# Unread products of TensorE in two waits of an attention layer, and more identity turns in front of its first stage

## The chip, the cores and the metric

The kernel runs on one core of a Trainium2 chip. The metric is device time in microseconds (us). Three runs of the kernel before gave 446.71, 447.01 and 447.96 us; the median is 447.01 us.

## The reference, cut to what matters

The layer takes x of 2048 rows and 256 columns (f32), normalises each row, and adds two branches to x: attention with 16 query heads and 4 key/value groups of 16 elements each, and a feed-forward branch with ternary weights.

```python
xn = _layernorm(x, axis=-1)
# attention
q = (xn @ Wq + bq)...; k = (xn @ Wk + bk)...; v = (xn @ Wv + bv)...
q_hat = q / (norm(q) + EPS);  k_hat = k / (norm(k) + EPS)
q_r = apply_rope(q_hat * alpha * sqrt(hd));  k_r = apply_rope(k_hat)
scores = einsum('bhtd,bhsd->bhts', q_r, k_r) / sqrt(hd)      # causal mask
y = einsum('bhts,bhsd->bhtd', softmax(scores), v) @ Wo + bo
# feed-forward
gu = xn @ ternary(w_gate_up).T;  h = silu(gate) * up
z = rms_norm(h) @ ternary(w_proj).T
out = x + y + z
```

## The kernel before, in words

The 2048 rows are 16 blocks of 128, and four blocks make a chunk of 512 rows. The work has three stages.

**Stage x.** VectorE computes the statistics of chunk 0 (`statistics`, line 576) and writes its normalised rows (line 797); GpSimd writes those of the other chunks (line 421). TensorE turns them, two blocks at a time (`x_turn`, line 914), ScalarE copies the turned blocks out (lines 501 and 502), and TensorE forms q, k and v (`qkv_block`, line 920) and adds the bias (line 923). ScalarE copies each result to `qkv` (line 506). Before the first `x_turn` TensorE turns an identity matrix `WARM[0]` = 22 times into a bank of PSUM that nobody reads (`keep_warm`, line 932), and once more `WARM[1]` = 12 times after the fourth block.

**Attention.** VectorE, helped by GpSimd, normalises and rotates q and k of a chunk (`squares`, `rope_a`, `rope_b`, `rope_c`, lines 626 to 670) and splits them into 16-bit parts in `qs`. TensorE then turns `qs` (`turn`, line 965 for the keys, line 969 for the four query blocks), and the turned blocks are copied out of PSUM into `stacks`, some by VectorE (line 304) and some by ScalarE (lines 301 and 304). After that come the steps of the chunk. A step is 128 keys against up to 512 query rows of four heads: TensorE makes the scores in two halves (S, line 1036), ScalarE takes the exponential of each half (line 528), GpSimd masks the diagonal squares of the steps that have one (line 457), and TensorE multiplies by the values (V, line 1053). The V of a step is issued two steps after its S (`LAG`). Chunk 0 has 16 steps, in four passes of 4, and every one of them has a masked square; chunk 1 has four passes of 8, of which the last 4 are masked.

**Feed-forward.** Products with the ternary weights (lines 1099 and 1115).

The order of TensorE in attention is written out by `attention_plan` as a list of entries: T (turn one group of a chunk), R (all turns of the chunk are copied out; a branch, not taken here, stands behind it at line 1021), S, V, O (output projection), M and W. For chunk 0 the plan is T for the query blocks 1, 2 and 3, then for the keys (k = 0), then for query block 4, then R, then the steps. Entries S, T and O take turns on three pairs of PSUM banks (`SLOT`), and an entry waits until the third one before it has been read (`FREED`). So the fourth turn of a chunk, that of the keys, waits for the copy of the first turned block. Banks 6 and 7 hold the sums of V in turn, one pass in bank 6 and the next in bank 7, and VectorE copies them out at the end of each pass (line 861, `acc_out`).

VectorE's own order around chunk 0 is: rotation and split of chunk 0, then `squares(1)` (lines 635 and 636), then its copies of turned blocks of chunk 0 (line 304), then `rope_a(1)` and `rope_b(1)` (lines 641 to 653, 321, 325, 327), then the copy of the first sum (line 861).

For chunk 1 the first two turns stand after step 15's S and the other three after the last V of chunk 0, and R(1) and the steps of chunk 1 follow. TensorE's entry R has two waits of its own, for VectorE's and for ScalarE's copies (lines 1018 and 1020).

Of the kernel before, what the change touches and what calls it, by code (L numbers as in the profile page):

```python
# [7 lines left out]
RATIO = HEADS // GROUPS  # L8
# [3 lines left out]
CH = 512  # L12
# [18 lines left out]
GU_PIECES = (2 * F // 128) * C // WPIECE  # L31
O_STEP = [7, 9, 7]
PIECE_PASS = [(2, 0), (2, 1), (2, 2)] + [(3, 0)] * 3 + [(3, 1)] * 3 + [(3, 2)] * 3
WARM = [22, 12]
BOUND_OK = 40.0
TURN_AHEAD = [[1], [], [2, 3], [4], [5], [6], [7], []]
POOL_BLOCKS = [1, 0, 0, 0]
UNITS = [1, 2, 3, 0, 4]
# [48 lines left out]
def layer_kernel(nc, x_d, wq_d, bq_d, wk_d, bk_d, wv_d, bv_d, wo_d, bo_d, alpha_d, wgu_d, wp_d,  # L87
# [14 lines left out]
    with ctx:  # L102
        def sb(name, shape, dt):
            return ctx.enter_context(nc.sbuf_tensor(name, shape, dt))

        def sem(name):
            return ctx.enter_context(nc.semaphore(name))
# [3 lines left out]
        xh = sb("xh", [128, 2, T], f16)  # L111
# [43 lines left out]
        identh = sb("identh", [128, 128], f16)  # L155
# [32 lines left out]
        pp = ctx.enter_context(nc.psum_tensor("pp", [128, 8, 512], f32))  # L188

        def pair(slot):  # L190
            return pp[:, 2 * slot:2 * slot + 2, :]
# [4 lines left out]
        def pairh(slot):  # L196
            return pair(slot).rearrange("p b t -> p (b t)").bitcast(f16)
# [31 lines left out]
        acc_out = sem("acc_out")  # L229
# [674 lines left out]
        def _(pe):  # L904
            mm = nc.tensor.matmul

            def x_turn(pb, dst):
                if 2 * pb < BPC:
                    pe.wait_ge(xn_dve, 2 * pb + 2)
                else:  # L910
                    pe.wait_ge(xn_ready, 2 * pb + 2 - BPC)
                for a in range(2):
                    for b in range(2):
                        ins = nc.tensor.transpose(dst[:, (2 * a + b) * BLK:(2 * a + b + 1) * BLK],
                                                  xn[:, 2 * pb + b, 128 * a:128 * (a + 1)], identf[:, :])
                ins.then_inc(xT_psum, 1)
# [5 lines left out]
            def qkv_bias(dst):  # L922
                mm(dst, bsel[0:65, :], brow[0:65, :], start=False, stop=True).then_inc(qkv_psum, 1)  # L923

            def qkv_bank(b):
                return pp[:, 2 + b % 4, 0:QKV]

            pe.wait_ge(const_ready, 1)
            def keep_warm(n):

                for _ in range(n):
                    nc.tensor.transpose(pp[:, 7, 0:BLK], identf[:, :], identf[:, :])

            keep_warm(WARM[0])
            x_turn(0, pp[:, 0, :])
            pe.wait_ge(wqkv_in, 48)
            for pb in range(PAIRS):
# [11 lines left out]
                if pb == 1:  # L949

                    pe.wait_ge(bias_ready, 1)
                    for b in range(4):
                        qkv_bias(qkv_bank(b))
                    keep_warm(WARM[1])

# [3 lines left out]
            def turn(c, k, dst):  # L959
                two = 2 * ROWS  # L960
                if k == 0:
                    for n in range(BPC):
                        for g in range(GROUPS):
                            col = ROWS * (HEADS + 2 * g)
                            ins = nc.tensor.transpose(dst[:, BLK * (GROUPS * n + g):BLK * (GROUPS * n + g + 1)],  # L965
                                                      qs_rows[:, n, col:col + two], identh[:, :])
                else:
                    for u in range(HEADS // 2):
                        ins = nc.tensor.transpose(dst[:, BLK * u:BLK * (u + 1)], qs_rows[:, k - 1, two * u:two * (u + 1)],  # L969
                                                  identh[:, :])  # L970
                return ins

            def row_scores(c):

                base = c * HEADS * BPC
                for h, tb in [(h, tb) for h in range(HEADS) for tb in range(BPC)]:
                    rows = slice(64 * (h % 2), 64 * (h % 2) + SPLIT)
                    width = CH * c + BLK * (tb + 1)
                    pe.wait_ge(rm_done, base + BPC * h + tb + 1)
                    for k in range(0, width, 512):  # L980
                        w = min(512, width - k)
                        ins = mm(pp[:, k // 512, 0:w], qst[rows, c % 2, h // 2, BLK * tb:BLK * (tb + 1)],
                                 kst[rows, h // RATIO, k:k + w], start=True, stop=True)
                    ins.then_inc(rm_scores, 1)
                pe.wait_ge(rm_written, base + HEADS * BPC)
                for tb in range(BPC):
                    if tb:
                        pe.wait_ge(rm_turned_out, BPC * c + tb)
                    turn(c, tb + 1, pairh(2)).then_inc(rm_turned, 1)
                pe.wait_ge(rm_turned_out, BPC * (c + 1))  # L990
# [13 lines left out]

            pe.wait_ge(xh_ready, PAIRS)
            pe.wait_ge(qkv_ready, 2 * PAIRS)
            for e in plan:
                kind = e[0]
                if kind in "TOWM":
                    if FREED[e]:  # L1010
                        pe.wait_ge(*FREED[e])
                if kind == "T":
                    _, c, k = e
                    pe.wait_ge(stack_ready, 2 * c + (1 if 0 < k < BPC else 2))
                    turn(c, k, pairh(SLOT[e])).then_inc(turned, 1)
                elif kind == "R":
                    c = e[1]
                    pe.wait_ge(turned_out, sum(e not in BY_ACT for e in plan if e[0] == "T" and e[1] <= c))
                    if c < 2:
                        pe.wait_ge(turned_out_act, 2 * (c + 1))  # L1020
                    with nc.tensor.If(big > 0):
                        if c:
                            n0 = min(n for n, st in enumerate(steps) if st[0] == c)
                            pe.wait_ge(probs_ready, 2 * n0)
                        row_scores(c)
                elif kind == "S":
                    n = e[1]
                    c, i, s = steps[n]
                    off = offset(n)
                    for p in range(2):  # L1030
                        u = ("S", n, p)
                        if FREED[u]:
                            pe.wait_ge(*FREED[u])
                        for j in range(2):
                            rows = slice(64 * j, 64 * j + 64)
                            ins = mm(pair(SLOT[u])[:, j, off:CH], kst[rows, i, BLK * s:BLK * (s + 1)],  # L1036
                                     qst[rows, c % 2, RATIO // 2 * i + p, off:CH], start=True, stop=True)
                        ins.then_inc(scores_ready, 1)
                elif kind == "V":
                    n = e[1]  # L1040
                    c, i, s = steps[n]
                    off = offset(n)
                    if s == 0:
                        if i == 0:
                            pe.wait_ge(v_ready, c + 1)
                        if RATIO * c + i >= 2:
                            pe.wait_ge(acc_out, RATIO * c + i - 1)
                    if n in MASKED:
                        pe.wait_ge(masked, MASKED[n])
                    else:  # L1050
                        pe.wait_ge(probs_ready, 2 * n + 2)
                    for r in range(RATIO):
                        ins = mm(acc(i)[32 * r:32 * r + 32, off:CH], vst[:, s, i, :], probs_v[:, n % PRING, r, off:CH],  # L1053
                                 start=s == 0, stop=n == LASTV[(c, i)])
                    ins.then_inc(values_done, 1)
                elif kind == "O":
                    out_projection(e[1], pair(SLOT[e]))
                elif kind == "M":
                    pe.wait_ge(maxima_ready, 1)
                    mm(pair(SLOT[e])[:, 0, 0:128], ra[:, 0:128], identf[:, :], start=True, stop=True).then_inc(maxima_psum, 1)  # L1060
                elif kind == "W":
                    u = e[1]
                    pe.wait_ge(w_quant, NPIECE)
                    dst = pair16(SLOT[e])
                    for k in range(16):
                        if u < 2:
                            a, r = divmod(k, 8)
                            col = (8 * u + r) * C + 128 * a
                        else:
                            ht, dt = divmod(k, 2)  # L1070
                            col = 2 * F // 128 * C + dt * F + 128 * ht
                        ins = nc.tensor.transpose(dst[:, 128 * k:128 * (k + 1)], wq[:, col:col + 128], identb[:, :])  # L1072
                    ins.then_inc(w_turned, 1)
# [87 lines left out]
```

## Time and profile before

| | us |
|---|---|
| median of three runs | 447.01 |
| profiled execution, its own time | 446.48 |
| its span, first to last instruction | 444.60 |
| TensorE busy | 395.0 (89%) |
| ScalarE busy | 334.2 (75%) |
| VectorE busy | 279.9 (63%) |
| GpSimd busy | 153.1 (34%) |

The profile is of one execution. Its span is 1.88 us shorter than its own time, and its own time is 0.53 us under the median of the runs. "PE" is TensorE's products, "PEld" its weight loads, DVE is VectorE, ACT ScalarE, POOL GpSimd. [...] Starts are in us from the first instruction.

### The profile page before, as it was taken

The page shows a single profiled execution, that of the slowest core. Times are in us where ns is not written, and L with a number is a line of the kernel's source. Part 1 is how long each engine was busy: PE and PEld are TensorE (multiplying, and loading weights), DVE is VectorE, ACT ScalarE, POOL GpSimd, SP SyncE. Part 2 cuts the span into 40 slices and gives each one's busy share as a digit, 9 for nine tenths or more (in the row PEclk, how much of TensorE's full clock was granted, in tenths as well). Part 3 has the DMA queues.
Part 4 walks back from the last instruction along what each step waited for, and adds up shares of the span by engine and source line. Part 5 has one row for each costly group of instructions (what it writes and reads, how often), then busy time and mean ns, then how long its engine had stood idle before and what let it go on. Part 6 is the DMA issues. An engine that isn't in the chain of part 4 may idle for free.

```text
span 444.6 us, 7614 instructions
## 1 busy us (share of the span) xinstructions
PE 395.0 (89%) x2916; PEld 156.4 (35%) x2916; DVE 279.9 (63%) x558; ACT 334.2 (75%) x456; POOL 153.1 (34%) x216
## 2 busy tenths in 40 slices
PE   4799588798889998899988989989899899999995
PEld 3465312332222241122221321211223366566664
DVE  3999685728925419993154589867223585766665
ACT  1165378678988969899969799999998655656561
POOL 4576076960322023402020060110201345555452
PEclk9699769799999999999999999999999999999999
DMA  6500001100100000110000011110000000101011
GB/s 212 114 1 0 2 3 59 38 2 1 47 19 9 26 1 0 49 54 19 25 4 24 25 49 50 46 63 10 25 0 1 26 0 1 48 1 49 1 47 49
DMA packets 15563, 13.37 MB, mean 30 GB/s; under 512 B 6048, under 2 KB 12960, under 8 KB 15520
## 3 DMA queue, kind: packets, MB, share of 16 engines
q1 hardware_dynamic: 14272, 12.20, 8.6%
q10 hardware_dynamic: 1248, 0.59, 0.5%
q8 instruction: 28, 0.46, 0.4%
q14 instruction: 15, 0.12, 0.1%
HBM read 6.50 MB, written 2.10 MB: 19 GB/s over the span
## 4 chain that ended last, share of the span: by engine, by line
PE 39%; ACT 32%; issue 14%; DVE 11%; POOL 2%; DMA 1%; POOLq 0%; DVEq 0%; ACTq 0%
ACT probs L528 31%; PE pp L1099 12%; PE pp L1053 10%; PE pp L1036 5%; PE pp L1115 5%; PE pp L1000 3%; POOL probs L457 1%; DMA x<-in_L_attn_x_dram 1%; DVE stats L576 1%; PE pp L965 1%; ACT stacks L301 1%; PE pp L1082 1%; PE pp L1072 1%; DVE probs L797 1%; PE pp L969 1%
## 5 line engine op out<-in xcount | busy, mean ns | idle before, releaser
L528 ACT ACTIVATE probs<-pp 128x1024 f32<-128x1024 f32 (+3 forms) x320 | 256.9, 968 | 30.4 <-PE pp L1036 30.0
L1053 PE MATMUL pp<-probs,vst 128*32 128x512 f32 (+3 forms) x1280 | 153.0, 550 | 3.2 <-POOL probs L457 2.1
L457 POOL TENSOR_SCALAR_AFFINE_SELECT probs<-probs 128x256 f32<-128x256 f32 x128 | 61.3, 492 | 222.9 <-ACT probs L528 221.1
L1036 PE MATMUL pp<-stacks 64*128 64x512 f16 (+3 forms) x640 | 107.3, 364 | 26.8 <-ACT probs L528 12.7
L1036 PEld LDWEIGHTS pp<-stacks 64*128 64x128 f16 x640 | 26.9, 94 | 163.3 <-ACT probs L528 135.7
L480 POOL TENSOR_TENSOR probs<-probs 128x512 f32<-128x512 f32 x28 | 42.7, 1525 | 35.7 <-ACT probs L549 35.6
L1099 PE MATMUL pp<-xh,qkv 128*128 128x512 f16 x128 | 48.5, 379 | 1.4 <-DVE probs L890 1.4
L1099 PE MATMUL pp<-xl,qkv 128*128 128x512 f16 x128 | 48.5, 379 | 0.0
L540 ACT ACTIVATE probs<-pp 128x512 f32<-128x512 f32 x32 | 19.1, 597 | 30.3 <-PE pp L1099 30.1
L1053 PEld LDWEIGHTS pp<-probs,vst 128*32 128x32 f32 x1280 | 25.7, 108 | 44.0 <-issue 28.6
L890 DVE TENSOR_TENSOR probs<-probs,pp 128x512 f32<-128x512 f32 x32 | 21.9, 685 | 20.3 <-ACT probs L540 17.4
L861 DVE COPY yraw<-pp 128x512 f32<-128x512 f32 x16 | 11.0, 690 | 34.1 <-PE pp L1053 34.1
L1115 PE MATMUL pp<-qkv,stacks 128*128 128x256 bf16 x256 | 32.5, 273 | 0.0
L734 DVE RECIPROCAL yden<-yden 128x512 f32<-128x512 f32 (+1 forms) x9 | 26.9, 2989 | 7.5 <-DMA yden<-yraw 7.5
L1115 PEld LDWEIGHTS pp<-qkv,stacks 128*128 128x128 f16 x256 | 25.1, 98 | 8.6
L920 PE MATMUL pp<-wqkv,xT 128*128 128x384 f32 x64 | 24.8, 520 | 0.2 <-ACT xT L501 0.2
L895 DVE TENSOR_TENSOR stacks<-probs,stacks 128x512 f16<-128x512 f32 x32 | 24.8, 775 | 0.1
L304 DVE COPY stacks<-pp 128x1024 f16<-128x1024 f16 x14 | 9.6, 690 | 23.7 <-PE pp L969 22.6
L546 ACT CAST stacks<-probs 128x512 f16<-128x512 f32 x32 | 19.6, 611 | 3.8 <-DVE probs L890 3.8
L833 DVE TENSOR_TENSOR x<-pp,x 128x1024 f32<-128x1024 f32 x3 | 3.7, 1224 | 26.5 <-PE pp L1000 26.5
L549 ACT ACTIVATE probs<-probs 128x512 f32<-128x512 f32 x32 | 20.2, 630 | 0.0
L506 ACT COPY qkv<-pp 128x384 f32<-128x384 f32 x16 | 7.4, 482 | 14.9 <-PE pp L923 14.9
(147 smaller groups left out, 392.4 us busy)
## 6 DMA issues: line engine op xcount, KB each, us to landing
x<-in_L_attn_x_dram SPq DMA_DIRECT2D x4, 512.0 KB, 9.6
w<-in_L_ffn_w_gate_up_dram SPq DMA_DIRECT2D x8, 256.0 KB, 2.7
ynum<-yraw SPq DMA_DIRECT2D x16, 128.0 KB, 2.7
yden<-yraw SPq DMA_DIRECT2D x16, 128.0 KB, 2.8
out_dram<-x SPq DMA_DIRECT2D x3, 512.0 KB, 3.0
w<-in_L_ffn_w_proj_dram SPq DMA_DIRECT2D x4, 256.0 KB, 3.3
out_dram<-x SPq DMA_DIRECT2D x4, 128.0 KB, 1.8
wqkv<-in_L_attn_Wq_dram ACTq DMA_DIRECT2D x1, 256.0 KB, 8.9
```

What stands on the lines that cost most here:

```text
L457: nc.gpsimd.affine_select(out=v, in_=v, compare_op=ALU.is_ge, fill=0.0, base=0, pattern=[[0, 2], [1, BLK]], channel_multiplier=-1).then_in ...
L480: nc.gpsimd.tensor_tensor(ssum[:, c % 2, :], ssum[:, c % 2, :], sq[:, n % 2, :], ALU.add).then_inc(ssum_ready, 1)
L528: nc.scalar.activation(probs_v[:, n % PRING, 2 * p:2 * p + 2, off:CH], pair(SLOT[("S", n, p)])[:, :, off:CH], ACT.Exp, scale=exp_scale).th ...
L549: nc.scalar.activation(sq[:, m % 2, :], hbuf[:, m % 3, :], ACT.Square).then_inc(sq_ready, 1)
L734: link(nc.vector.reciprocal(den, den))
L890: nc.vector.tensor_tensor(hbuf[:, n % 3, :], silu[:, n % 2, :], pp[:, 2 * (n % 2) + 1, :], ALU.mult).then_inc(h_ready, 1)
L895: nc.vector.tensor_tensor(hparts[:, m % HR, 1, :], hbuf[:, m % 3, :], hparts[:, m % HR, 0, :], ALU.subtract).then_inc(lo_ready, 1)
L920: mm(dst, xT[:, a, BLK * b:BLK * (b + 1)], wqkv[:, a, :], start=a == 0, stop=False)
L1036: ins = mm(pair(SLOT[u])[:, j, off:CH], kst[rows, i, BLK * s:BLK * (s + 1)], qst[rows, c % 2, RATIO // 2 * i + p, off:CH], start=True, sto ...
L1053: ins = mm(acc(i)[32 * r:32 * r + 32, off:CH], vst[:, s, i, :], probs_v[:, n % PRING, r, off:CH], start=s == 0, stop=n == LASTV[(c, i)])
L1099: ins = mm(pp[:, 2 * (n % 2) + half, :], wguT[:, a, F * half + 128 * ht:F * half + 128 * (ht + 1)], part[:, a, CH * c:CH * (c + 1)], start ...
L1115: ins = mm(pp[:, 4 + tb, 0:C], hparts[:, n % HR, k, BLK * tb:BLK * (tb + 1)], wpT[:, ht, :], start=ht == 0 and k == 0, stop=ht == NHT - 1 ...
```

## The change

It has three parts, all of them in what TensorE is told to do.

1. `WARM[0]` goes from 22 to 36: there are 14 more identity turns in front of the first `x_turn`.
2. A helper `keep_busy(n, bank)` issues n products of 128 rows by 512 columns (16-bit operands `identh` and the first 512 columns of `xh`) into bank 6 or 7, where nothing reads them. Eight are issued in chunk 0 right after the turn of query block 3, that is in front of the turn of the keys.
3. The same helper runs at R: five products in chunk 0, seven in chunk 1, each in front of R's waits. Those of chunk 1 go to bank 6 and wait until the sum of the third pass has been copied out.

```diff
-WARM = [22, 12]
+WARM = [36, 12]
+BUSY_T, BUSY_R = 8, [5, 7]
...
             pe.wait_ge(xh_ready, PAIRS)
             pe.wait_ge(qkv_ready, 2 * PAIRS)
+
+            def keep_busy(n, bank):
+
+                for _ in range(n):
+                    mm(pp[:, bank, :], identh[:, :], xh[:, 0, 0:CH], start=True, stop=True)
+
             for e in plan:
...
                     turn(c, k, pairh(SLOT[e])).then_inc(turned, 1)
+                    if c == 0 and k == UNITS[2]:
+                        keep_busy(BUSY_T, 7)
                 elif kind == "R":
                     c = e[1]
+                    if c == 0:
+                        keep_busy(BUSY_R[0], 7)
+                    elif c == 1:
+                        pe.wait_ge(acc_out, RATIO - 1)
+                        keep_busy(BUSY_R[1], 6)
                     pe.wait_ge(turned_out, sum(e not in BY_ACT for e in plan if e[0] == "T" and e[1] <= c))
```

## Rows read from the trace of the kernel before

**Rows 1.** The page: TensorE's granted clock in 40 slices of 11.1 us

```profile
PEclk9699769799999999999999999999999999999999
```

**Rows 2.** Half-microsecond stretches with a clock change: length, busy (count) per engine, PEclk

```profile
50.00:50.50 0.50, 0.50 (x7) 0.50 (x8) 0.50 (x1) 0.00 (x0) 0.00 (x0) 0.65 0.00 0
63.50:64.00 0.50, 0.50 (x8) 0.13 (x4) 0.47 (x2) 0.50 (x1) 0.43 (x1) 0.69 0.00 0
84.00:84.50 0.50, 0.27 (x2) 0.12 (x4) 0.50 (x1) 0.00 (x0) 0.50 (x2) 0.79 0.00 0
91.00:91.50 0.50, 0.50 (x6) 0.16 (x8) 0.50 (x1) 0.50 (x1) 0.23 (x1) 0.89 0.05 16
```

**Rows 3.** Timeline of stage x: start, length, instructions, idle before

```profile
4.97 4.66 PE L932 MATMUL pp<-identf 128*128 128x128 f32 x22 [4.97 <-POOL vst L402]
13.74 2.09 PE L914 MATMUL pp<-identf,probs 128*128 128x128 f32 x8 [4.11 <-DVE probs L797]
23.36 1.48 PE L932 MATMUL pp<-identf 128*128 128x128 f32 x12
23.08 1.63 ACT L506 COPY qkv<-pp 128x384 f32<-128x384 f32 x4 [6.13 <-PE pp L923]
```

**Rows 4.** The chain of waits from stage x to the steps: start, length

```profile
25.93 1.63 DVE rb L626 x2
...
49.24 0.70 DVE stacks L304
...
49.99 1.79 PE pp L965 x16
51.80 1.87 ACT stacks L301
53.67 0.57 issue
...
54.89 2.65 ACT probs L528 x3
```

**Rows 5.** Timeline of the turns of chunk 0 and of chunk 1

```profile
46.07 1.50 PE L969 MATMUL pp<-identh,qs 128*128 128x128 f16 x24 [0.61 <-issue]
80.65 1.06 PE L965 MATMUL pp<-identh,qs 128*128 128x128 f16 x16
84.23 1.45 PE L1036 MATMUL pp<-stacks 64*128 64x512 f16 x6 [2.08 <-ACT stacks L301]
```

**Rows 6.** Timeline of the feed-forward: two of its 128x512 products, back to back

```profile
350.06 0.38 PE L1099 MATMUL pp<-xl,qkv 128*128 128x512 f16 x1
350.27 0.38 PE L1099 MATMUL pp<-xh,qkv 128*128 128x512 f16 x1
```

**Rows 7.** Timeline of the exponentials: where passes and chunk 1 begin

```profile
62.26 4.33 ACT L528 ACTIVATE probs<-pp 128x1024 f32<-128x1024 f32 x6 [1.42 <-PE pp L1036]
68.09 4.90 ACT L528 ACTIVATE probs<-pp 128x1024 f32<-128x1024 f32 x8 [0.51 <-PE pp L1036]
84.93 5.61 ACT L528 ACTIVATE probs<-pp 128x1024 f32<-128x1024 f32 x6 [1.32 <-PE pp L1036]
90.96 5.67 ACT L528 ACTIVATE probs<-pp 128x1024 f32<-128x1024 f32 x7 [0.42 <-PE pp L1036]
```

**Rows 8.** Timeline of two masks, of VectorE beside the second, and of V

```profile
57.60 0.41 POOL L457 TENSOR_SCALAR_AFFINE_SELECT probs<-probs 128x256 f32<-128x256 f32 x1 [0.27 <-ACT probs L528]
64.27 1.28 POOL L457 TENSOR_SCALAR_AFFINE_SELECT probs<-probs 128x256 f32<-128x256 f32 x1 [0.33 <-ACT probs L528]
63.70 1.57 DVE L327 TENSOR_TENSOR ra<-ra,rb 128x1280 f32<-128x1280 f32 x1
65.60 1.06 PE L1053 MATMUL pp<-probs,vst 128*32 128x512 f32 x8 [0.36 <-POOL probs L457]
88.38 1.93 PE L1053 MATMUL pp<-probs,vst 128*32 128x512 f32 x8
```

**Rows 9.** The stretch of chunk 1 in which S alone runs

```profile
84.23:88.38 4.15, 3.20 (x12) 0.59 (x13) 4.12 (x3) 3.45 (x4) 4.15 (x3) 0.51 0.02 4
```

## The prediction

> **What bounds the kernel now.** I read the page's line of the clock first [rows 1]: it dips in three places within the first 92 us and is full from there on. The change can act on these places alone, so the question is what each is worth. The first dip is in the second slice, 11 to 22 us. Half-microsecond stretches date the others [rows 2]: the clock falls at 50.15, rises at 63.8, falls at 84.3 and rises at 91.1. Ahead of each fall TensorE stood waiting: nothing ran from 9.63 to 13.74 [rows 3], nothing from 47.57 to 49.99 [rows 5, 4], nothing for 2.08 us before 84.23 [rows 5].
>
> Then the chain of waits [rows 4]. Through stage x it is VectorE's. The first time TensorE stands on it is 49.99: VectorE copies the first turned block out (49.24 to 49.94), which frees the banks for the keys' turn, TensorE turns the keys (1.79), ScalarE copies them (1.87), R's branch takes 0.57, and S is under way at 54.24 and gives the first exponential at 54.89. From there the chain alternates between ScalarE, TensorE and the masks.
>
> **Part 1, 14 more turns.** The 22 turns take 4.66 us, 0.21 each, while the 12 later ones at full clock take 1.48, 0.12 each [rows 3]. So the full PEclk that the page gives for the first slice is no reading of a full clock: most of these turns ran at half. If all 36 ran so, they would end at 4.97 + 36 x 0.21 = 12.6; the first x turn starts at 13.74, when VectorE's rows are there [rows 3]. They delay nothing; the margin is 1.1 us. Do they gain? The idle time in front of x shrinks from 4.11 us to between 1.1 and 2.4 (if the extra ones run at 0.12 they end at 11.3), so the first four blocks of q, k and v may be done at full clock, up to 2 us earlier. But their copies end by 24.71 [rows 3], and VectorE comes to them at 25.93 [rows 4]: 1.2 us are to spare already. The end of stage x may come 0.5 us earlier, and TensorE's first turns of chunk 0 with it, but VectorE is at other work until it copies the first of them at 49.24. I take 0. Bounds: 0, and a gain of 0.5.
>
> **Part 2, eight products in front of the keys' turn.** Two products of this shape start 0.21 us apart at full clock [rows 6]; their length of 0.38 contains the time to drain, which overlaps. Eight take 1.7 us, from the end of the first three turns at 47.57 [rows 5] to 49.3. The keys' turn can't start before 49.94 [rows 4], so they are hidden, with 0.6 us to spare. If the clock holds, the keys' 16 turns take 1.06, as those at 80.65 [rows 5], and not 1.79 [rows 4]. From these ends the gain on the chain is 0.7; I write 0.71, since ScalarE now starts 1.81 after 49.99 and would start 1.10 after it. The eight turns behind them save half as much again, 0.36, so VectorE copies the last block and begins on chunk 1 about 1.07 us earlier.
>
> **Part 3 at R of chunk 0, five products.** They start at about 51.5 and end at 52.6; ScalarE's copy ends at 52.96 (49.99 + 1.10 + 1.87), so they too are hidden. At half clock (0.43 each, twice the 0.21) they would end at 54.8, behind turns that end near 52.6, and past the 54.24 at which S starts now: that cover is gone if part 2 fails, and it costs 0.5 us. With the clock held the first exponential comes 0.50 us after its S starts (the idle 0.51 before a pass at full clock [rows 7]), and not 0.65 [rows 4]: 0.15 less. So the first exponential starts 0.86 us earlier, at 54.03.
>
> **What then is late in chunk 0.** The first pass takes 7.37 us from exponential to exponential (54.89 to 62.26), the second 5.83, one at full clock 5.41 (4.90 and its idle 0.51) [rows 4, 7]. If TensorE's clock were all that matters, holding it would give 0.86 + 1.96 + 0.42 = 3.24 us. I don't believe it. Every step of chunk 0 waits for a mask, and the masks run beside VectorE's rotation of chunk 1. One mask takes 0.41 where it is undisturbed and 1.28 beside line 327, and the V at 65.60 waited for that one; it ended at 65.55, 0.28 after line 327 did (63.70 + 1.57 = 65.27) [rows 8]. VectorE's chain is 1.07 us earlier in the changed kernel, no more. So this V starts at about 64.5 whatever TensorE does, and the gain up to there is 1.07, that is 0.2 on top of the 0.86. Bounds for this term: 0, and 3.24 - 0.86 = 2.38.
>
> [...]
>
> **Part 3 at R of chunk 1, seven products.** From 82.15 they take 1.5 us, to 83.7, and S starts at 84.23 behind ScalarE's copy and the branch [rows 5]. Hidden, with 0.5 to spare; the sum they wait for was copied out two passes back. The exponential comes 0.70 after its S (84.93 [rows 7] less 84.23) and would come after 0.50: a gain of 0.2. The other price of the low clock here is ScalarE's idle 0.42 before 90.96 [rows 7], after a V of 1.93 where one at full clock takes 1.06 [rows 8]. It goes if the clock holds to 91. But between the two lies a stretch in which S alone runs and ScalarE sets the pace [rows 9]: TensorE shows 3.20 us of work in 4.15 at half clock, so some 1.6 to 2 at full. That is thin, and the change puts nothing there. Bounds for this term: a gain of 0.42, and a loss of 0.9 for each step that would run at half clock where S and V are dense (V 1.93 and, from 1.45 for three halves [rows 5], S 0.9 make 2.8 a step, against 5.61 / 3 = 1.87 for its exponentials). I take a gain of 0.1, near the row of 0.42 but with that doubt in it.
>
> **The sum** against the profiled execution's own time of 446.48: 0 + 0.71 + 0.15 + 0.2 + 0.2 + 0.1 = 1.36, which gives 445.1. The runs' median is 0.53 higher; from 447.01 the same step gives 445.7, my forecast. One doubt goes with it: one trace can't show whether the clock falls at the same place in every run. Where the keys' turn already runs at full clock, the 0.71 isn't there to be gained.
>
> **The rivals.**
> (A) All of it: the clock holds through both chunks and the masks bind less than I say. For it: the clock is full from 91 us on, though TensorE waits there now and then. Against: rows 8. The gain is 3.24 + 0.62 = 3.9 at most, or 2.0 if it gets half: 443.1 to 445.0.
> (B) Held across the waits only, with little to gain: the 0.71 is missing in most runs, and the low clock comes back where S alone runs. That leaves 0.1 to 0.8 us, 446.2 to 446.9. For it: the thin stretch [rows 9]. Against: the chain does show the keys' turn at half clock.
> (C) Slower: the fall is only postponed, from a place where ScalarE sets the pace to one where TensorE does, the V at 88.38 and the steps behind it. The clock was low for 6.8 us in chunk 1 [rows 2], of which 4.15 lay on the S-only stretch and cost next to nothing. If all 6.8 lie on dense steps, they are 2.4 steps at 0.9, 2.2 us, against 0.42 now: 1.8 lost. Less the 1.06 of chunk 0 and 0.2, that is 0.5 slower, 447.5. If in chunk 0 too the 13.7 us of low clock move behind the start of V, they cover 1.9 first passes at 1.96, 3.6 us against 2.4 now, 1.2 more: 448.7. It decides from the point where the low clock costs 1.3 us more than it did.
> (D) The change doesn't do what it says: the clock falls in spite of the products, and the five of them at half clock cost 0.5: 447.5. I count it with (C).
>
> **How the numbers follow.** Forecast 0.50 (its own range 445.1 to 446.1), A 0.13, B 0.27, C and D 0.10. A measurement of this kernel tells about 0.3%, 1.34 us, from no change. The forecast sits on that bound: of its 0.50 I count 0.30 as faster, 0.20 as the same. With A that makes faster 0.43; B and a part of C make the same 0.49; slower 0.08. The range leaves out the better half of A and the worse end of C: 444.4 to 447.4.
>
> **What would show it right or wrong.** Right: no dip of the clock in the second slice; the keys' 16 turns in about 1.1 us; the first exponential of chunk 0 at 54.0; that of the third pass (68.09 now) at 66.9 to 67.2; a mask of 1.2 us or more that ends just behind line 325 or 327. Wrong on chunk 0: a third pass that starts before 66.5. Wrong on the products: an S that waits for them at either R. (C) would show as a low clock while V at 1.9 us follow each other and ScalarE idles between exponentials.

## The result, and the profile after

The changed kernel takes 449.61 us (median of 6 runs, 448.91 to 450.12). The kernel before, run beside it, takes 447.29 (6 runs, 446.71 to 447.96). The ratio is 1.0048, with an interval of 1.0033 to 1.0062: slower, by about 2.2 us, where 445.7 was forecast. The profiled execution of after took 448.92 us with a span of 447.2; before it was 446.48 and 444.6, so the two traces differ by 2.6 us of span. From R on, TensorE's lines are 14 higher now: S is line 1050, V 1067, the branch at R 1035.

The clock first, as in [rows 1], TensorE's granted clock in tenths of full speed (9 is 90% or more):

```profile
PEclk9999979889999899999998999999999999999999
```

The dip in the second slice is gone and the mean of the granted clock over the span rose from 0.967 to 0.977, in a slower kernel. So the lost time isn't more time at low clock. That the 14 turns took the dip away isn't shown: E2 and E3 below have the same 36 turns, and their traces show the low clock from 15.2 to 18.6 and from 15.6 to 19.0 us (before: 12.6 to 19.4). The view of short stretches, as in [rows 2], dates the two new small dips:

```profile
146.50:147.00 0.50, 0.50 (x10) 0.16 (x8) 0.00 (x0) 0.50 (x1) 0.00 (x0) 0.93 0.00 0
150.00:150.50 0.50, 0.50 (x6) 0.14 (x8) 0.00 (x0) 0.50 (x2) 0.00 (x0) 0.66 0.00 0
235.50:236.00 0.50, 0.50 (x8) 0.12 (x4) 0.00 (x0) 0.50 (x2) 0.00 (x0) 0.67 0.00 0
239.00:239.50 0.50, 0.50 (x8) 0.00 (x0) 0.00 (x0) 0.50 (x2) 0.00 (x0) 0.91 0.70 262
```

The clock falls at 146.9 and at 235.7, that is 0.9 and 1.3 us after TensorE had stood for 2.24 and 1.80 us (to 146.00 and 234.39, in the timeline below); the falls of before at 50.15 and 84.3 came 0.16 and 0.07 us behind such a wait. The chain of waits of after at chunk 1, to be held against the rows of chunk 1 in [rows 5]:

```profile
78.67 0.89 PE pp L966 x16
79.57 0.45 PE pp L970 x8
80.01 1.51 PE pp L1012 x7
81.52 3.84 issue
85.36 0.54 PE pp L1050 x2
86.00 0.80 ACT probs L529
```

The seven products end at 81.52, and then TensorE stands for 3.84 us on "issue", that is on nothing that the profile shows as a releaser. ScalarE's copy of the keys, which S waited for before (2.08 idle, released by `stacks`), had ended by 81.47. The timeline says so, and it has two more such rows, at R of chunk 2 and of chunk 3:

```profile
79.60 1.87 ACT L302 COPY stacks<-pp 128x2048 f16<-128x2048 f16 x1 [1.22 <-PE pp L966]
85.36 1.38 PE L1050 MATMUL pp<-stacks 64*128 64x512 f16 x6 [3.84 <-issue]
146.00 0.61 PE L1050 MATMUL pp<-stacks 64*128 64x512 f16 x4 [2.24 <-issue]
234.39 0.61 PE L1050 MATMUL pp<-stacks 64*128 64x512 f16 x4 [1.80 <-issue]
```

The third of these is no news of the change: the timeline of before has it too, at 231.86. It also has a small one behind R of chunk 2, inside a V:

```profile
144.73 0.63 PE L1053 MATMUL pp<-probs,vst 128*32 128x256 f32 x6 [0.95 <-issue]
231.86 0.60 PE L1036 MATMUL pp<-stacks 64*128 64x512 f16 x4 [1.80 <-issue]
```

What stands at each of these places is R's branch, the one that is not meant to do anything here: the part behind it (`row_scores`) is jumped over. The records of TensorE's sequencer give its length:

```
branch at R of chunk      0            1            2             3
before: start, us    53.82 0.37   83.77 0.41   141.13 0.51   228.49 3.32
after:  start, us    52.07 0.37   81.63 3.69   142.19 3.75   231.06 3.29
```

At R of chunks 1 and 2 it went from 0.41 and 0.51 to 3.69 and 3.75. How the 2.5 us came together can be read from the exponentials (start in after less start in before): the first of chunk 0 is 1.96 earlier (52.93 against 54.89, [rows 4]), of which 1.04 is there already at VectorE's first copy (48.20 against 49.24, [rows 4]); its third pass is 2.14 earlier (65.95 against 68.09, [rows 7]); the first of chunk 1 is 1.07 later (86.00 against 84.93), so R(1) took 3.2 us; the first of chunk 2 is 3.37 later, so R(2) took 2.3; of these 0.83 come back since the idle 0.95 at 144.73 is gone; and it stays at 2.53 to the end. The 1.04 is of that execution and not of the change: VectorE's first normalised rows start at 11.25 against 11.74, and in E6 below, with the same instructions of TensorE up to there, its first copy starts at 49.22, as before.

The timeline of chunk 0 in after shows what the prediction was about:

```profile
4.96 6.78 PE L933 MATMUL pp<-identf 128*128 128x128 f32 x36 [4.96 <-POOL vst L403]
48.95 1.07 PE L966 MATMUL pp<-identh,qs 128*128 128x128 f16 x16 [1.64 <-DVE stacks L305]
52.49 0.77 PE L1050 MATMUL pp<-stacks 64*128 64x512 f16 x6 [0.96 <-ACT stacks L302]
52.93 4.33 ACT L529 ACTIVATE probs<-pp 128x1024 f32<-128x1024 f32 x6 [1.01 <-PE pp L1050]
60.30 4.33 ACT L529 ACTIVATE probs<-pp 128x1024 f32<-128x1024 f32 x6 [1.42 <-PE pp L1050]
65.95 4.90 ACT L529 ACTIVATE probs<-pp 128x1024 f32<-128x1024 f32 x8 [0.51 <-PE pp L1050]
```

The keys' turn takes 1.07 and not 1.79, and the first exponential comes 4.73 after VectorE's first copy and not 5.65. The mechanism of chunk 0 is there. The loss is elsewhere.

### The profile page after: what moved, and what is told of

Its sections match the earlier page's. It is cut to its first block, busy times and chain, and to the rows that moved or that the text cites. A ratio compares the mean times of both kernels' runs of the same rounds, so it can differ in the third digit from the quotient of the medians.

```text
span 447.2 us, 7682 instructions
## 1 busy us (share of the span) xinstructions
PE 398.4 (89%) x2950; PEld 157.6 (35%) x2950; DVE 279.1 (62%) x558; ACT 334.2 (75%) x456; POOL 152.8 (34%) x216
## 4 chain that ended last, share of the span: by engine, by line
PE 40%; ACT 30%; issue 14%; DVE 11%; POOL 2%; DMA 1%; POOLq 0%; DVEq 0%; ACTq 0%
ACT probs L529 29%; PE pp L1113 11%; PE pp L1067 11%; PE pp L1050 6%; PE pp L1129 5%; PE pp L1001 3%; POOL probs L458 1%; DMA x<-in_L_attn_x_dram 1%; DVE stats L577 1%; PE pp L966 1%; PE pp L1096 1%; PE pp L970 1%; PE pp L1086 1%; DVE nvb L569 1%; DVE nva L568 1%
## 5 line engine op out<-in xcount | busy, mean ns | idle before, releaser
L921 PE MATMUL pp<-wqkv,xT 128*128 128x384 f32 x64 | 22.8, 486 | 0.0
L1113 PEld LDWEIGHTS pp<-xh,qkv 128*128 128x128 bf16 x128 | 12.7, 99 | 14.1 <-DVE probs L891 1.9
```

Of the source, the lines that this page charges most:

```text
L921: mm(dst, xT[:, a, BLK * b:BLK * (b + 1)], wqkv[:, a, :], start=a == 0, stop=False)
L1113: ins = mm(pp[:, 2 * (n % 2) + half, :], wguT[:, a, F * half + 128 * ht:F * half + 128 * (ht + 1)], part[:, a, CH * c:CH * (c + 1)], start ...
```

## The theory, and what stands against it

**Theory: the code moved.** The page of the profile lists a queue by the name of instruction. In after it reads as follows (before: 28 packets, 0.46 MB):

```profile
q8 instruction: 29, 0.48, 0.5%
```

**Rival 1: the products.** The seven, or their new wait for `acc_out`, hold up R of chunk 1, and chunk 2 is disturbed by what follows. **Rival 2: the clock** has moved to where it costs (rival C of the prediction).

## The experiments

Ratios are against runs of the kernel before on the same chips; its median beside E1 to E4 was 446.86, beside E5 to E8 447.24, beside E9 to E11 445.93. All the figures are in the table behind E11.

**E1: the kernel before, with code that never runs.** Nothing is added that executes; the part jumped over in chunk 0 is 34 products longer.

```diff
+DEAD = 34
...
+                        if c == 0:
+                            for _ in range(DEAD):
+                                mm(pp[:, 7, :], identh[:, :], xh[:, 0, 0:CH], start=True, stop=True)
```

> The kernel before with 34 products inside the body of chunk 0's branch, which is never taken: nothing that runs is added, but TensorE's code behind it lies 68 instructions further on, as in the changed kernel. [...] Then R(1) and R(2) take 3.7 us each here, as in the changed kernel (0.41 and 0.51 before), and the median is 4 to 5 us above the kernel before, with chunk 0 unchanged. Rival (the products in TensorE's queue ahead of the branch, or its clock, make the branch slow): nothing such is in this kernel, so it takes the time of the kernel before within 0.3%, and both branches take 0.5 us.

Measured: 449.66 against 446.86, ratio 1.0055 (1.0034 to 1.0076). The branches at R of chunks 1 and 2 take 3.29 and 3.61. From the chain of waits of this kernel, behind the same copy by ScalarE:

```profile
81.46 1.87 ACT stacks L302
83.34 3.49 issue
86.82 0.63 PE pp L1040 x2
```

So 68 instructions that are never executed are enough for a loss as large as that of the change. Rival 1 isn't needed for it, nor rival 2: the products, the added turns and the wait aren't in this kernel. The size was expected at 4 to 5 us and is 2.8 by the medians; the profiled execution, the slowest of the six, is 4.7 us of span over before's.

**E2: the changed kernel, with 84 such products in the same place**, which moves the three later branches, R(1), R(2) and R(3), 168 instructions further.

> [...] Theory (code loading): both branches take 0.4 to 0.5 us instead of 3.7, R(3) keeps its 3.3, and the median falls by 4.5 us against the changed kernel, to about 445.3 (0.3 to 0.5% under the kernel before): what is left is the gain of the products. Rival (the products or the clock make the branches slow): no change, 449.6.

Measured: 446.71 (12 runs), ratio 0.9991 (0.9971 to 1.0011), where after has 1.0048. R of chunk 1 takes 0.42 with its seven products and its wait in place, and S waits there for ScalarE's copy alone (0.57). That clears rival 1. The median is 1.4 us above the 445.3 that was expected. What was not expected: the branch of chunk 0, whose own position is that of after, now takes 3.78, since its target moved on; and chunk 2's takes 2.30. Adding dead code buys one branch and sells another.

**E3: part 1 alone**, 36 turns, no products.

```diff
-WARM = [22, 12]
+WARM = [36, 12]
```

> Part 1 alone: 36 turns in front of x, 22 before; no unread products. The code moves by 28 instructions. Theory (code loading): by the positions, R(2) becomes slow (3.7 us) and R(1) stays at 0.4; chunk 2 starts 2.3 us later, 0.9 of it is made up within four steps, and the median is 1.3 to 1.6 us above the kernel before. Rival (part 1 is free, as the prediction said, and the slow branches come from parts 2 and 3): within 0.3 us of the kernel before.

Measured: 449.13, ratio 1.0056 (1.0035 to 1.0075). The turns end early enough and the first exponential of chunk 0 is 0.09 us from before's, so on the chain they are worth nothing. But they are 28 instructions, and R of chunk 2 takes 3.79 with them, R of chunk 3 4.90 instead of 3.32: an addition that hides fully where it runs comes with a loss of half a per cent. The loss is 2.3 us where 1.3 to 1.6 were expected, and not all of it is branches. The profiled execution (451.68, 5.3 us of span over before's) lost 1.5 at chunk 2, 1.6 at R of chunk 3, and 1.1 each in the first passes of chunks 1 and 3, where the clock was low from 87.2 to 94.1 and from 237.4 to 244.3.

```profile
4.97 5.96 PE L932 MATMUL pp<-identf 128*128 128x128 f32 x36 [4.97 <-POOL vst L402]
13.74 0.66 PE L914 MATMUL pp<-identf,probs 128*128 128x128 f32 x4 [2.81 <-DVE probs L797]
```

The first pass of chunk 1 in this kernel, to be held against [rows 7]:

```profile
84.90 5.61 ACT L528 ACTIVATE probs<-pp 128x1024 f32<-128x1024 f32 x6 [1.02 <-PE pp L1036]
88.35 1.93 PE L1053 MATMUL pp<-probs,vst 128*32 128x512 f32 x8
91.18 1.94 PE L1053 MATMUL pp<-probs,vst 128*32 128x512 f32 x8
93.76 4.99 ACT L528 ACTIVATE probs<-pp 128x1024 f32<-128x1024 f32 x8 [0.90 <-PE pp L1036]
102.91 5.61 ACT L528 ACTIVATE probs<-pp 128x1024 f32<-128x1024 f32 x6 [4.15 <-PE pp L1036]
```

From first exponential to second pass it takes 18.01 us, against 16.92 before. The low clock lasts 6.8 us in both, but here it begins 2.3 us into the pass and in before 0.6 us ahead of it. So it lies on the steps in which S and V follow each other, V at 1.9 us and ScalarE idle between exponentials: the signs that the prediction gave for its rival C.

**E4: parts 2 and 3 alone**, 40 instructions more than before.

```diff
-WARM = [36, 12]
+WARM = [22, 12]
```

> [...]
```diff
+HINTED, HINT_BACK = [1, 2, 3], 8
...
+            hint_at = {plan.index(("R", c)) - HINT_BACK: c for c in HINTED}
+            for at, e in enumerate(plan):
+                if at in hint_at:
+                    hints[hint_at[at]] = pe.mark_branch_hint_location()
...
-                    with nc.tensor.If(big > 0):
+                    branch = pe.br_eq(big, 0, on_true=f"rm_next_{c}", on_false=f"rm_body_{c}")
+                    if c in hints:
+                        branch.branch_hint(hints[c])
+                    with nc.body(f"rm_body_{c}"):
```

> [...] Code loading: R(1) and R(2) stay at 0.4 to 0.5 us, R(3) falls from 3.3 to about 0.5, chunk 3 starts up to 2.8 us earlier, and the median is 1.5 to 2.8 us under the kernel before. [...]

> The changed kernel with the same three hints: all that it adds runs, the code lies where it lies in the changed kernel. Code loading: R(1), R(2) and R(3) take 0.4 to 0.5 us in place of 3.7, 3.8 and 3.3, and the median is 5 to 7 us under the changed kernel, 1.1 to 1.9 us under e5, which is what the products are worth. Rival (the change costs time by itself): it stays above e5.

> The 8, 5 and 7 products without the 14 more turns, with the three hints. If part 1 is worth nothing on the chain, as the prediction said, it takes the time of e6 within 0.5 us. Rival (the earlier full clock in stage x is worth something): 0.5 to 1 us more than e6.

> The 8 and 5 products of chunk 0 alone (no seven products at R of chunk 1, 22 turns), with the three hints. The prediction put 1.06 us on chunk 0 and 0.3 on chunk 1: the first exponential of chunk 0 0.9 us earlier than in e5, that of chunk 1 1.1 earlier, chunk 1 as long as in e5, and the median 0.3 us above e7. Rival (holding the clock through chunk 1's wait is worth more, as e4's trace hints, where chunk 1 gained 0.5 by its second pass): the median 0.5 to 0.9 us above e7.

Measured: E5 445.63, ratio 0.9968 (0.9947 to 0.9988). R of chunk 3 still takes 3.27, the hint did nothing there. The kernel is faster all the same: the idle 0.95 behind R of chunk 2 isn't in its trace, which gives 0.83 of the 1.2 us that it has gained when chunk 3 begins. E6 441.86, ratio 0.9881 (0.9855 to 0.9908): all four branches take 0.33 to 0.52. It is the fastest kernel of the study, and more than the expected 5 to 7 us under after (7.75); under E5 it is by 3.8 where 1.1 to 1.9 were expected, since E5 kept its slow branch. E7 443.37, 0.9915 (0.9884 to 0.9946). E8 444.95, 0.9957 (0.9939 to 0.9975), with 2.94 at R of chunk 3. E7 was expected within 0.5 us of E6 and is 1.5 above it by the medians; the intervals overlap, and the traces show 0.5 of it, in the first pass of chunk 1, where E7's clock fell (16.91 against 16.39). What the 14 turns are worth with quick branches stays open. E8 was expected 0.3 above E7 and is 1.6 above; its trace loses 1.5 at R of chunk 3 and 0.5 up to chunk 2, so it doesn't price the seven products. In E6, E7 and E8 the clock held through the first pass of chunk 0, which no other kernel showed, and there the masks take over. The hints aren't shown to be the cause of that: the first of them stands at 77.6 us, and up to the branch of chunk 0 E6 has after's instructions and E7 and E8 have E4's, whose clocks fell at 54.8 and 57.2 instead of 65. E6's timeline of the second pass, to be held against [rows 8, 7]:

```profile
62.58 1.57 DVE L329 TENSOR_TENSOR ra<-ra,rb 128x1280 f32<-128x1280 f32 x1
57.36 8.51 POOL L459 TENSOR_SCALAR_AFFINE_SELECT probs<-probs 128x256 f32<-128x256 f32 x11 [0.20 <-ACT probs L530]
64.48 1.42 PE L1077 MATMUL pp<-probs,vst 128*32 128x512 f32 x8 [1.40 <-POOL probs L459]
66.15 1.50 PE L1077 MATMUL pp<-probs,vst 128*32 128x384 f32 x8
66.22 0.66 ACT L530 ACTIVATE probs<-pp 128x256 f32<-128x256 f32 x2 [1.80 <-PE pp L1060]
68.31 4.90 ACT L530 ACTIVATE probs<-pp 128x1024 f32<-128x1024 f32 x8 [1.42 <-PE pp L1060]
```

GpSimd is at masks without a gap for 8.5 us beside VectorE's lines 327 and 329 (325 and 327 in before). The V for which [rows 8] had 65.60, and the prediction 64.5, starts at 64.48 after TensorE stood 1.40 for a mask. The clock falls right behind that wait (0.57 of full speed in the half microsecond from 65.0, low to 68.5), so the V's run at 1.42 and 1.50 where TensorE sets the pace, and the third pass begins at 68.31, later than the 68.09 of before. The first pass gained 1.2 us and the second gave back 2.4.

**E9: the products at the old positions.** `WARM = [9, 5]` makes TensorE's program exactly as long as before, with all 20 products in it.

```diff
-WARM = [36, 12]
+WARM = [9, 5]
```

> All the products of the change, but 9 and 5 identity turns in place of 36 and 12, so that TensorE's program is as long as before and the branches at R of chunks 1, 2 and 3 stand where they stood. Theory (the 68 added instructions moved the later code): branches 0.4, 0.5 and 3.3 us as before, the keys' turn 1.1, the first exponential of chunk 0 0.8 to 0.9 sooner after VectorE's first copy, the first pass of chunk 1 in 16.4 if the clock holds there; in all 0.9 to 1.9 us under the kernel before, 445 to 446.3. Rival (the products themselves, or their wait, make R of chunk 1 slow): R takes 3.7 again and the time is that of the changed kernel, 449. Fewer turns ahead of x cost nothing by the first look; by a rival they cost up to 0.5.

Measured: 445.09 against 445.93, ratio 0.9981 (0.9956 to 1.0005), which can't be told from no change, where after was 0.48% slower. The branches take 0.37, 0.41, 0.44 and 3.33, before's to within 0.07. The profiled execution took 445.06 and its span is 443.2, 1.4 under before's. Its rows in the order of the prediction:

```profile
50.06 1.07 PE L966 MATMUL pp<-identh,qs 128*128 128x128 f16 x16 [1.63 <-DVE stacks L305]
54.05 4.33 ACT L529 ACTIVATE probs<-pp 128x1024 f32<-128x1024 f32 x6 [1.01 <-PE pp L1050]
64.58 1.06 PE L1067 MATMUL pp<-probs,vst 128*32 128x512 f32 x8 [0.18 <-POOL probs L458]
67.07 4.90 ACT L529 ACTIVATE probs<-pp 128x1024 f32<-128x1024 f32 x8 [0.50 <-PE pp L1050]
80.97 1.67 PE L1012 MATMUL pp<-xh,identh 128*128 128x512 f16 x7
83.21 0.82 PE L1050 MATMUL pp<-stacks 64*128 64x512 f16 x6 [0.56 <-ACT stacks L302]
83.71 5.61 ACT L529 ACTIVATE probs<-pp 128x1024 f32<-128x1024 f32 x6 [1.12 <-PE pp L1050]
```

**E10: the kernel before, all hints effective.** As E5, with 34 never-run products in chunk 2's part, which move the branch of chunk 3 by 68.

```diff
                     with nc.body(f"rm_body_{c}"):
+                        if c == 2:
+                            for _ in range(DEAD):
+                                mm(pp[:, 7, :], identh[:, :], xh[:, 0, 0:CH], start=True, stop=True)
```

> The kernel before with the three hints, and 34 products in the part of chunk 2 that is never run, so that the branch at R of chunk 3 stands 68 instructions later. Theory: all four branches take 0.3 to 0.8, R of chunk 3 saves 1.9 us, and the time is 443.5 to 444.3, 0.7 to 0.8% under before; the rest up to the kernel of the change with hints (1.2%) is what the products are worth with no branch in the way, 1.5 to 2 us. Rival: the hint at R of chunk 3 has no effect in this kernel wherever the branch stands: 3.3 there, and 445.6.

Measured: 442.17 against 445.93, ratio 0.9907 (0.9873 to 0.9942), branches 0.37, 0.44, 0.55 and 0.45. The time is under the 443.5 to 444.3 that were expected. The hint works at chunk 3 once the branch stands elsewhere; the place alone isn't enough, as after's branch there, 68 instructions further on without a hint, takes 3.29. E5's and E10's instruction packets there start at 228.3 and 231.4, and at 225.5 and 228.7, with the branch at 227.34 and 227.50: in E10 a packet starts 2.0 us ahead of the branch, in E5 none starts between the hint at 222.7 and the branch. The other hinted kernels go the same way: a packet 1.8 to 2.1 us ahead and 0.48 to 0.58 at the branch in E6, E7 and E11, none between hint and branch and 2.94 in E8. What a packet holds, no trace shows.

**E11: the seven products of chunk 1 alone, with hints** (E6 changed as below, and 27 never-run products in chunk 2's part).

```diff
-WARM = [36, 12]
-BUSY_T, BUSY_R = 8, [5, 7]
+WARM = [22, 12]
+BUSY_T, BUSY_R = 0, [0, 7]
```

> The kernel before with the three hints, the seven products at R of chunk 1 alone (no products in chunk 0, 22 turns), and 27 products in the never-run part of chunk 2. Theory: the products of chunk 0 are given back by the masks in its second pass, so that only the seven count: all branches quick, the first pass of chunk 1 in 16.4 us against 16.9, and 0.5 us less than the same kernel without the seven, 443.0 to 443.8. Rival: the gain needs the products of chunk 0 too: no difference from the kernel without the seven.

Measured: 442.99, ratio 0.992 (0.9893 to 0.9948). No gain over E10 was seen, and the theory was wrong here: the first pass of chunk 1 took 17.92 us, since the clock was low from 85.6 to 92.4, beginning 1.8 us into the pass, much as in E3. It shows something else, in chunk 0, where this kernel has no products at all:

```profile
50.08 1.07 PE L967 MATMUL pp<-identh,qs 128*128 128x128 f16 x16 [1.81 <-DVE stacks L306]
```

The keys' turn ran at full clock all the same, because in this execution the clock fell at 54.9 and not at 50.2.

All of them together. "First exp." is the time from VectorE's first copy of a turned block to the first exponential, "pass 1, 2" that from exponential to exponential of chunk 0's first two passes, "chunk 1" its first pass; all in us. Branches, times and spans are those of the profiled execution, which in E1, E6 and E10 was the slowest of six, so its span doesn't compare with the median.

| | branches at R, chunks 0 to 3 | first exp. | pass 1, 2 | chunk 1 | span | median | ratio |
|---|---|---|---|---|---|---|---|
| before | 0.37 0.41 0.51 3.32 | 5.65 | 7.37 5.83 | 16.92 | 444.6 | 447.29 | |
| after | 0.37 3.69 3.75 3.29 | 4.73 | 7.37 5.65 | 16.92 | 447.2 | 449.61 | 1.0048 |
| E1 dead code | 0.37 3.29 3.61 3.69 | 5.44 | 6.84 6.37 | 17.23 | 449.3 | 449.66 | 1.0055 |
| E2 after, dead code | 3.78 0.42 2.30 3.38 | 8.16 | 7.16 5.41 | 16.39 | 444.9 | 446.71 | 0.9991 |
| E3 turns alone | 0.37 0.32 3.79 4.90 | 5.55 | 7.37 6.19 | 18.01 | 449.9 | 449.13 | 1.0056 |
| E4 products alone | 0.37 0.33 3.31 3.30 | 4.73 | 6.95 6.07 | 16.39 | 443.8 | 445.80 | 0.9975 |
| E5 before, hints | 0.36 0.44 0.77 3.27 | 5.54 | 7.37 6.18 | 16.70 | 443.8 | 445.63 | 0.9968 |
| E6 after, hints | 0.37 0.44 0.33 0.52 | 4.73 | 6.15 8.21 | 16.39 | 441.8 | 441.86 | 0.9881 |
| E7 22 turns, hints | 0.37 0.44 0.33 0.58 | 4.73 | 6.15 8.27 | 16.91 | 442.2 | 443.37 | 0.9915 |
| E8 8 and 5, hints | 0.37 0.35 0.32 2.94 | 4.73 | 6.15 8.30 | 17.31 | 444.2 | 444.95 | 0.9957 |
| E9 products in place | 0.37 0.41 0.44 3.33 | 4.73 | 7.37 5.65 | 16.92 | 443.2 | 445.09 | 0.9981 |
| E10 before, all hints | 0.37 0.44 0.55 0.45 | 5.53 | 6.75 6.45 | 16.98 | 442.1 | 442.17 | 0.9907 |
| E11 seven, hints | 0.37 0.35 0.47 0.48 | 4.73 | 7.37 5.66 | 17.92 | 442.1 | 442.99 | 0.9920 |

**Where a branch is slow.** For R of chunks 1 and 2 without hints, with the place of branch and target in the compiled program:

```
R, kernel      branch  target   us        R, kernel      branch  target   us
1, before, E9   1126    1450   0.41       2, before, E9   2325    2777   0.51 0.44
1, E3           1154    1478   0.32       2, E3           2353    2805   3.79
1, E4           1166    1490   0.33       2, E4           2365    2817   3.31
1, after, E1    1194    1518   3.69 3.29  2, after, E1    2393    2845   3.75 3.61
1, E2           1362    1686   0.42       2, E2           2561    3013   2.30
```

## Why the prediction was wrong, point by point

- **The step that failed is "Part 3 at R of chunk 1"**, with the words "S starts at 84.23 behind ScalarE's copy and the branch. Hidden, with 0.5 to spare". The branch stood in the sum as the fixed 0.57 of [rows 4]. Measured in its place: 3.69 at R of chunk 1, 3.2 us on the chain, and 3.75 at R of chunk 2, 2.3 us less 0.83, where the prediction had no step at all. That is 4.7 us lost against 1.36 to be gained. E1, E9 and E6 show it: the longer code without the products loses as much as the change did, the products without the longer code lose nothing, and with all of after's instructions and a hint ahead of each branch R of chunks 1 and 2 take 0.44 and 0.33.
- **What led there**: the added instructions were priced by their duration alone. Each was hidden, so the term was 0; that 68 of them also move all that follows had no place in the sum. The timeline of before had the warning, 1.80 us of "issue" at 231.86 behind R of chunk 3, and the prediction looked only at the places on which the change acts.
- **Part 1 at 0** was right for the chain (E3: 0.09 us) and wrong for the kernel: E3 is 0.56% slower, in its trace by slow branches at chunks 2 and 3 and by a low clock that fell on dense steps.
- **The keys' turn, 0.71**: 1.79 became 1.07, in each of the seven traces with the eight products; of the six without them five have 1.56 to 1.89, and E11 has 1.07. **S, 0.15**: the first exponential comes 4.73 after the copy instead of 5.65, which is 0.92 where the two terms gave 0.86. But E11 has the 4.73 without any products: the doubt written behind the sum was justified, and in some executions this gain isn't there to be made.
- **The rest of chunk 0, 0.2, by the masks**: in E9 the third pass starts at 67.07, in the forecast's 66.9 to 67.2, and the V at 64.58 where 64.5 was said. In after both are some 1.1 earlier still with all of VectorE's chain (63.45 and 65.95), so the sign "wrong if before 66.5" would have misled. The reason given holds only in part: in E9 and after the clock was low again from 55, so the mask's wait was short (0.18). Where the clock did hold (E6 to E8) the cap stood at 64.48. The term of 2.38 for that case was never reached: E6's third pass is 0.22 later than before's, for the clock fell behind the wait for the mask. The mask that this V waited for ended at 64.43, 0.28 behind line 329 (62.58 + 1.57 = 64.15; line 327 in before), as the one of [rows 8] ended 0.28 behind line 327; that it waits for the line isn't shown beyond these two ends.
- **The seven products at R of chunk 1**: hidden as said (E9: S waits 0.56 for ScalarE's copy, and the exponential comes 0.50 behind S). They take 1.67 us there, near the 1.64 of six starts 0.21 apart and a length of 0.38 [rows 6]. E9 takes 11.23 us from the fourth pass to chunk 1, against 11.43, but so do E5 and E10 without these products (11.26 both): that the 0.2 is theirs isn't shown. **The last 0.1** stands for a wide spread: the first pass of chunk 1 takes 16.39 where the clock holds (E2, E4, E6), 16.70 to 17.31 in most others, and 17.92 and 18.01 (E11, E3) where the 6.8 us of low clock begin some 2 us into the pass. It held in three of the seven traces with the seven products and in none of the six without.
- **The sum**: 1.36 were forecast against the profiled execution. E9, with the branches as before, took 445.06 against 446.48, 1.42 less. By the ratio it is 0.8 (from 0.2 slower to 2.0 faster). The 1.42 is near the 1.36 in part by luck: 0.22 of it is a shorter idle behind R of chunk 2, for which the sum had no term, and the last 0.1 didn't come. As far as one trace shows, the sum had the right size for a kernel whose code stands still, and the range of 444.4 to 447.4 held no room for one in which it moves.
- **The rivals**: none of them was the cause of after's loss. C named a loss by a postponed fall of the clock; in after the low clock of chunk 1 lasts 6.8 us as before and its first pass takes the same 16.92. C did happen in other kernels: in the place that it named in E3 and E11, where it cost 1.1 and 1.0 us against before (C said 1.8 if all of the low clock lay on dense steps), though in E3 without any products, and in a place not foreseen in the second pass of E6 to E8.
- **What the products are worth with all branches quick** stays open. E6 (0.9855 to 0.9908) and E10 (0.9873 to 0.9942) overlap, and their spans are 441.8 and 442.1. By E10, which has 0.9% without any products, most of E6's 1.2% is the hints'.

## What to carry to other kernels

Where an engine's program has a jump over inline code, ask of every added instruction not only where it runs but what it moves: compare the lengths of the branches in the two traces, and look for idle time put down to "issue" behind a branch, in the kernel before already. To test a change for it, add as much code that never runs, and compare the change at equal code positions. A hint ahead of the branch can take the wait away: with three hints, and the branch of chunk 3 moved by code that never runs, the four branches of the kernel before took 0.37 to 0.55 us and its time fell by 0.9% (E10), more than the products were worth in any pair of runs here.

## What the hardware showed that was not expected

- A branch on TensorE's sequencer takes 0.32 to 0.58 us (once 0.77) or 2.3 to 4.9 us, by where it and its target stand; a long one ends 2.30 to 2.76 us (once 3.95) behind the start of a packet of instructions. In after a long one costs 1.5 (R of chunk 2) to 3.2 us (R of chunk 1) of span.
- Code that never runs has a price: 68 instructions of it, 0.55% (E1).
- The same hint is without effect at R of chunk 3 in one place (E5, 3.27) and works with the branch 68 instructions further on (E10, 0.45), where a packet starts 2.0 us ahead of the branch. What sets the places apart isn't shown; E8 (2.94) stands with E5, E6, E7 and E11 (0.48 to 0.58) with E10.
- The clock doesn't fall at the same place in every execution: at 50.2 in before, 0.2 us behind a wait that ended at 49.99, and at 54.9 in E11, 4.8 behind the same wait (to 50.08), with the same work of TensorE ahead of it. What 6.8 us of low clock cost goes by what they fall on: about 0.5 us in chunk 1's first pass where they begin 0.6 ahead of it (before, 16.92 against 16.39), 1.6 where they begin 2.3 into it (E3, 18.01).
